# The next head pair's table written by ScalarE in five parts, and another order of near pieces

### Which function is being tuned?

```python
q, k, v = shape(ln(x) @ wq), shape(ln(x) @ wk), shape(ln(x) @ wv)
scores = jnp.einsum('bhqd,bhkd->bhqk', q, k)
scores = scores + compute_bias(rel_bias, s, s)      # by bucket of key - query
attn = jax.nn.softmax(scores, axis=-1)
out = jnp.einsum('bhqk,bhkd->bhqd', attn, v)        # then @ wo
x = x + layernorm(out @ wo)
x = x + layernorm(moe(ln(x)))                       # 8 experts, gelu, top 2 gates
```

### What was edited?

The pieces of the first chunk of a batch are sorted so that near ones stand last among those that are not in pairs, and those of the last chunk so that near ones stand first. VectorE no longer writes the table of the next pair inside the loop; ScalarE writes it with five instructions at steps (slot, step) (6, 12), (6, 13), (7, 0), (7, 1) and (7, 3). VectorE waits for it at the first near piece of the next pair's first slot, and for the far constants at that slot's last piece. The first pair's table is still written by VectorE, ahead of the loop.

```diff
--- before.py
+++ after.py
@@ -101,7 +101,15 @@
                     pairs += [(t, even, "less"), (t, even, "pair")]
                     plain = [kc for kc in plain if kc not in (even, even + 1)]
             rest += [(t, kc, "single") for kc in plain]
+    if c == 0:
+        rest.sort(key=lambda piece: piece[2] == "near")
+    if c == CHUNKS - 1:
+        rest.sort(key=lambda piece: piece[2] != "near")
     return rest[:1] + pairs + rest[1:]
+
+
+FIRST_NEAR = min(u for u, piece in enumerate(piece_plan(0)) if piece[2] == "near")
+TABLE_AT = {(6, 12): "shift", (6, 13): 0, (7, 0): 1, (7, 1): 2, (7, 3): 3}
 
 
 def piece_of(c, u):
@@ -895,6 +903,23 @@
                                          rowc[64 * h:64 * h + 32, 0:QT].unsqueeze(2).broadcast_to((32, QT, 128)), ACT.Copy,
                                          scale=farv[64 * h:64 * h + 32, 0, bass.ds(2 * pair + h, 1)]).then_inc(far_set, 1)
 
+            def next_table(i, part):
+
+
+                if part == "shift":
+                    act.wait_ge(t2_in, 16 * (i + 2))
+                    act.wait_ge(m_far, (i + 1) * SLOTS)
+                    nc.scalar.activation(tab[:, :, 3:6, :], t2f[:, :, :].rearrange("p h (n u) -> p h n u", u=128), ACT.Copy).then_inc(tab_set, 1)
+                    return
+                h = part % 2
+                one = farv[:, 1, bass.ds(2 * i + 2 + h, 1)]
+                if part < 2:
+                    nc.scalar.activation(tab[:, h, 6:9, :].rearrange("p n u -> p (n u)"), ones[:, 0:1].broadcast_to((128, BAND)), ACT.Copy,
+                                         scale=one).then_inc(tab_set, 1)
+                else:
+                    nc.scalar.activation(mpart[:, :, h, :, :, 1].rearrange("p c t k -> p c (t k)"),
+                                         rowc[:, 11:SEL].rearrange("p (c n) -> p c n", c=CHUNKS), ACT.Copy, scale=one).then_inc(far_add, 1)
+
             def rise_of_piece(G, g, u):
                 if piece_of(g % CHUNKS, u)[2] == "less":
                     act.wait_ge(pre_ready, G * PIECES + u + 1)
@@ -1035,6 +1060,8 @@
                     if s == 4 and g == SLOTS - 1 and not last:
                         act.wait_ge(st_ready, i * STEPS + (SLOTS - 1) * TT)
                         far_rows(i + 1, 0)
+                    if (g, s) in TABLE_AT and not last:
+                        next_table(i, TABLE_AT[g, s])
                     if s == INV_AT:
                         high_inverse(G)
                     if s == HIGH_AT:
@@ -1495,10 +1522,9 @@
                     if not has_piece(g, s, last):
                         return
                     ahead, u = piece_at(s)
-                    if u == 0 and g == SLOTS - 2:
-                        dve.wait_ge(m_col, G + 2)
-                        pair_table(i + 1, i + 1)
+                    if g + ahead == SLOTS and u == FIRST_NEAR:
                         dve.wait_ge(tab_set, 3 * i + 6)
+                    if g + ahead == SLOTS and u == PIECES - 1:
                         dve.wait_ge(far_add, 2 * i + 4)
                     piece_max(G + ahead, (g + ahead) % SLOTS, u)
```

### Where does the old version spend its time?

How to read it: one execution, slowest core, us unless ns; L and a number is a source line. 1 busy time by engine, 2 the same in 40 slices (tenths; PEclk the granted TensorE clock), 3 DMA queues, 4 the chain that set the end, 5 groups by cost and what they waited for, 6 DMA issues and landing times.

```text
span 3131.6 us, 56771 instructions
## 1 busy us (share of the span) xinstructions
PE 2860.9 (91%) x18785; PEld 1056.0 (34%) x18785; DVE 1894.2 (60%) x4727; ACT 1647.3 (53%) x2139; POOL 2277.1 (73%) x1033
## 2 busy tenths in 40 slices
PE   3499999999999999999999989999999999997887
PEld 1133333333333333333333333333333333322343
DVE  5565656566566656566556556565656656576676
ACT  2255555554555555554555545555555555556566
POOL 0088878888788878887888878887888888887100
PEclk9699999999999999999999999999999999999999
DMA  7000000000000000000000000000000000100001
GB/s 159 17 1 2 2 2 19 1 2 2 19 1 2 1 2 19 1 2 2 19 2 2 1 19 1 2 2 1 19 1 2 2 8 1 55 1 1 28 1 54
DMA packets 45691, 37.36 MB, mean 12 GB/s; under 512 B 21510, under 2 KB 43782, under 8 KB 45366
## 3 DMA queue, kind: packets, MB, share of 16 engines
q1 hardware_dynamic: 45366, 33.34, 4.1%
HBM read 28.39 MB, written 11.34 MB: 13 GB/s over the span
## 4 chain that ended last, share of the span: by engine, by line
PE 57%; issue 17%; DVE 15%; ACT 7%; DMA 1%; SPq 1%; DVEq 0%; ACTq 0%; POOL 0%; POOLq 0%
PE po L609 20%; PE st L579 17%; PE pre L591 6%; PE pm L547 4%; ACT prob L888 4%; DVE mpart L1238 3%; PE st L809 3%; DVE st L1255 3%; PE pm L639 3%; PE pm L553 2%; DVE pre L1235 2%; PE pm L618 1%; ACT o L921 1%; DMA t_scratch<-w_scratch 1%; ACT qk L869 1%
## 5 line engine op out<-in xcount | busy, mean ns | idle before, releaser
L519 POOL TENSOR_TENSOR acc<-acc,prob 128x1024 f32<-128x1024 f32 x896 | 2116.8, 2362 | 470.7 <-ACT prob L888 429.8
L888 ACT ACTIVATE prob<-st 128x1024 f32<-128x1024 f32 x1024 | 1016.0, 1021 | 1014.2 <-DVE st L1255 733.0
L609 PE MATMUL po<-prob,v 128*64 128x512 f32 x4096 | 994.9, 606 | 0.0
L579 PE MATMUL st<-qk 64*128 64x512 f16 x6144 | 843.4, 381 | 20.3 <-ACT prob L888 17.3
L1230 DVE CUSTOM_DVE_ANT_0 pre<-pre,ew 128x512 f32<-128x512 f32 x448 | 300.8, 713 | 587.1 <-issue 587.1
L1235 DVE CUSTOM_DVE_ANT_0 pre<-pre,tab 128x512 f32<-128x512 f32 x704 | 475.8, 716 | 107.8 <-issue 106.7
L579 PEld LDWEIGHTS st<-qk 64*128 64x128 f16 x6144 | 295.0, 95 | 350.7 <-ACT prob L888 58.4
L591 PE MATMUL pre<-qk 64*128 64x512 f16 x1600 | 312.7, 387 | 94.1 <-DVE mpart L1238 35.3
L609 PEld LDWEIGHTS po<-prob,v 128*64 128x64 f32 x4096 | 248.9, 136 | 439.2 <-issue 369.6
L579 PE MATMUL st<-eq,ek 64*128 64x512 f16 x2048 | 392.9, 380 | 0.0
L1238 DVE TENSOR_REDUCE mpart<-pre 128x2 f32<-128x1024 f32 x224 | 274.0, 1223 | 115.9 <-PE pre L591 112.9
(11 more groups left out here) (186 smaller groups left out, 2367.9 us busy)
## 6 DMA issues: line engine op xcount, KB each, us to landing
t_scratch<-w_scratch SPq DMA_DIRECT2D x2, 3072.0 KB
inv_r<-inv SPq DMA_DIRECT2D x260, 1.0 KB, 1.7
y<-x SPq DMA_DIRECT2D x2, 2048.0 KB, 11.6
qk<-x SPq DMA_DIRECT2D x8, 512.0 KB, 5.8
out<-qk SPq DMA_DIRECT2D x8, 512.0 KB, 3.8
w<-w_pairs SPq DMA_DIRECT2D x8, 384.0 KB, 3.8
t2f<-t_scratch SPq DMA_DIRECT2D x8, 384.0 KB, 4.6
t<-t_scratch SPq DMA_DIRECT2D x8, 384.0 KB, 3.2
```

What stands on the lines that cost most here:

```text
L519: nc.gpsimd.tensor_tensor(acc[g % 2][:, :, :], a, prob[:, n % RING, :, :], ALU.add).then_inc(sum_p, 1)
L579: last = nc.tensor.matmul(st[:, 2 * (n % 2) + h, :], w[64 * h:64 * h + 64, :], t[64 * h:64 * h + 64, :], start=(r == 0), stop=(r == len(te ...
L609: last = nc.tensor.matmul(po[64 * h:64 * h + 64, :], v[:, g // CHUNKS, j, 64 * h:64 * h + 64], prob[:, n % RING, h, :], start=(s == 0), st ...
L888: nc.scalar.activation(prob[:, n % RING, :, :], st[:, 2 * (n % 2):2 * (n % 2) + 2, :], ACT.Exp).then_inc(exp_done, 1)
```

### What were the times without the change?

| | |
|---|---|
| time, median of 3 runs | 3138.8 us (3134.37 to 3140.66) |
| the profiled execution's own time | 3133.59 us |
| its span | 3131.6 us |
| TensorE (PE) busy | 2860.9 us, 91% |
| VectorE (DVE) busy | 1894.2 us, 60% |
| ScalarE (ACT) busy | 1647.3 us, 53% |
| GpSimd (POOL) busy | 2277.1 us, 73% |
| chain that ended last, by engine | PE 57%, issue 17%, DVE 15%, ACT 7% |

### What happened to the run time?

The edit saved 1.1% of the run time.

The changed kernel takes 3105.57 us (median of 4 runs, 3101.29 to 3107.89) against 3139.4 us (3134.37 to 3140.66) of the kernel before: ratio 0.9894, 95% interval [0.9877, 0.9911], 34 us less. The forecast was 3105 us.

The account below looks back on a forecast made before the run. TensorE was taken to bound the kernel where the change acts, held up by VectorE at one place per head pair. Sum: 3138.8 - 42 + 8 = 3105 us, range 3092 to 3121.

Parts of the forecast that it names:

- The gain of 42 us: Two two-step stretches around the table writes: 9.50 + 6.60 - 10.1 = 6.0 us excess, once for each of seven tables.
- The reason for the wait: Seventh query slot: the near first piece needs the table, its score bank comes free late, TensorE idles 4.29 us.
- The writes' length: VectorE's writes in the seventh slot: copy 1.46 us, first fill 2.50 us, second 0.41 us.
- The slow clock: Stretch after the wait: 6.60 us at a granted clock of 0.74; the slow clock goes with the excess.
- ScalarE's price of 8 us: Five added ScalarE instructions, 2.0 us a pair; 1.2 us a pair charged for the first two before a "less" rectification.
- The order of pieces: First and last chunks: the new order keeps every operation and only shifts it by steps; charged nothing.
- the 8 us of uncertainty: Some 8 us of uncertainty for the new order of pieces, over 32 slots.
- The feared slower outcome: End of first chunk: five near pieces beside VectorE's band additions cost 51 us, about 3156 us; slower: 0.05.

### Why was the prediction right, and which of its steps were not?

**The main cause.** The kernel became faster because VectorE, which takes its instructions in order, no longer writes the next pair's table between the last piece of one slot and the first of the next (a piece is a block of scores whose row maxima VectorE finds). With those writes left out of the kernel before (and the waits for them), and the old order of pieces kept, it took 3101.2 us against 3136.97 us: 35.8 us, about 5.1 us in each of seven pairs. The prediction named this place. That its total, 3105 us, came within a microsecond of the measured 3105.57 us is in part luck: one of its terms was 6 us too large, and some 5 us that the new order brings were not in its sum.

**The gain of 42 us was too large.** The prediction looked at the two two-step stretches around the writes, 9.50 and 6.60 us long, set their undisturbed length at 10.1 us and so the excess at 6.0 us a pair. In the changed kernel they take 10.40 us, so 5.7 us less. The writes by themselves are worth less still, 5.1 us a pair and 36 us in all: without them slot 6, which had the writes, is 5.43 us shorter, but slot 7 behind it is 0.35 us longer.

**The reason for the wait was not quite the one given.** The prediction said that TensorE waits because the first piece is a near one and needs the table. With the new order alone, a single piece in front and the writes where they were, the kernel took 3133.23 us and TensorE still waited 4.13 us in a pair. Without the writes TensorE had no idle time behind the near piece in front. What held TensorE's bank was VectorE's program order: a single piece behind the writes came as late as a near one, and so did the band addition behind that piece, for which ScalarE waited. By its code the new order gives ScalarE time until the table is needed; ScalarE's writes in the old order were not tried.

**The writes' length was taken as VectorE's work; most of it was waiting for GpSimd.** The copy took 1.46 us and the first fill 2.50 us, but 0.56 and 0.41 us in the table written ahead of the loop, before GpSimd's additions: 3.0 us of waiting in 4.5 us. With all five writes put in other forms (the copy and the fills as maxima over one element, the small multiplications with their accumulator written out), still on VectorE and at the same place, they took 2.3 us and the kernel 3120.2 us against 3136.93 us: 16.7 us, nearly half of what leaving them out brings. The Trainium skill, page "SBUF — State Buffer", section "Who interferes with whom", says that VectorE's copies and multiplications by a scalar may use a pair of ports that they share with GpSimd, which one of the two engines holds for a whole instruction, and that reductions and the form that writes out its accumulator don't; by that rule the first kind waits here and the second doesn't, and the traces agree: 2.50 us against 0.54 us for 384 columns.

**Another place on VectorE hardly helped.** With the writes on VectorE one step later, in its idle time, and in the new order of pieces, they took 7.3 us instead of 4.5 us, because three of them and not two had to wait for an addition of GpSimd, and the kernel took 3132.21 us against 3136.97 us. So this place alone doesn't bring the gain. Five parts on VectorE at the places that ScalarE uses, and the forms that don't wait at a later place, were not tried; how much of the gain needs the change of engine stays open.

**The slow clock went with the wait, as forecast.** In the stretch behind the wait the granted clock was 0.74 before, a mix of the lower level of 1.2 GHz and the upper one of 2.4 GHz, and is 1.00 now, the upper one throughout; TensorE had stood idle 4.29 us before it fell. What the clock is worth shows in the kernel whose five writes don't wait for GpSimd: TensorE idles 2.03 us in each of the seven pairs, the granted clock of the 4.7 us behind it was 0.64 to 0.66 in three of them and 1.00 in the other four, and slot 6 took 46.2 to 46.7 us in the three and 45.5 us in the four. From this, some 1 us of the 5.1 us is an estimate for the clock's share.

**ScalarE's price of 8 us was right in sum and wrong in its parts.** Leaving its writes out of the changed kernel brought 9.1 us (3096.44 us); by the timelines it is 1.25 us in each of seven pairs. The mechanism is the one forecast: the writes stand right before the rectification of a "less" piece, and TensorE's next piece waits for it. But it happens twice in a pair, 0.68 us behind the first two writes and 0.58 us behind the third and fourth, where the prediction charged 1.2 us to the first two alone. The five writes take 2.7 us (0.83, 2 x 0.60, 2 x 0.34), not the estimated 2.0 us: in proportion to columns the short ones come out too cheap. From 384 to 64 columns the length falls by 0.26 us only.

**The order of pieces is worth a little, and was charged nothing.** With the writes still on VectorE it gave a ratio of 0.9991 [0.9982, 1.0001], some 3.7 us that are not clear of the noise. With the writes left out in both orders the kernel took 3101.2 us in the old and 3096.44 us in the new one, 4.8 us less; these intervals overlap too, but the timelines agree: slots 2 and 3 together are 0.28 us shorter, slots 6 and 7 together 0.5 us. So a near piece in front does cost a little. This lies within the 8 us of uncertainty that the prediction gave the order. The new order in the last chunk moved no step by more than a hundredth of a microsecond. The feared slower outcome, five near pieces in a row costing 1.6 us a slot, didn't happen: the slots that handle them became 0.10 us longer at most.

Set beside each other the terms are -36 us for the writes, -5 us for the order once they are gone, and +9 us for ScalarE, -32 us in all, against the 34 us [28, 39] that the ratio's interval of 0.9877 to 0.9911 gives. The three lead from one kernel to the next and so must add up; the 2 us between 32 and 34 us lie between two medians of the kernel before, 3136.97 and 3139.4 us.

### What carries over to other kernels?

Before an instruction is moved off an engine, compare its length with the same instruction's length elsewhere in the trace, and look at what the neighbours do meanwhile: 2.50 us beside 0.41 us was the sign of a wait here, and the wait followed the writes to the other place on that engine. Beside GpSimd's unbroken additions, the copy and the multiplications became cheap on VectorE only in other forms. And the move to ScalarE, which had 47% idle time, was not free (9.1 us): look at which instruction behind the new one another engine is waiting for.

### What did the runs show of the hardware that was not expected?

A VectorE instruction of 64 columns that takes 0.24 us alone took 2.19 to 2.33 us behind GpSimd's additions, as long as one of 768 columns (2.12 us): the size of the instruction hardly counts, the rest of the addition does. The held instructions ended 0.04 to 0.42 us behind the end of an addition. Several of them in a row waited for the next addition each: three took 2.12, 2.51 and 2.33 us. GpSimd loses little by it: three additions took 7.40 us with two such instructions in between, and 7.21 us with VectorE writing in the other forms.

The multiplication that also writes out its accumulator took 0.27 us for 64 columns, with 0.09 us for reading the accumulator, and did not wait, where the plain one takes 0.24 us alone.

TensorE's clock was low not only behind each of the seven waits of 4.29 us. In the kernel whose five writes don't wait for GpSimd, the wait is 2.03 us, and the granted clock of the 4.7 us behind it was 0.64 to 0.66 in three pairs of seven; in the seventh the six score matmuls right behind it took 1.49 us, where 0.81 us is usual. In the other four pairs the same wait was followed by a clock of 1.00, as here in the fourth:

```profile
1470.86 0.39 PE L592 MATMUL pre<-ew,qk 64*128 64x512 f16 x2 [2.02 <-DVE mpart L1237]
1471.09 0.81 PE L580 MATMUL st<-qk 64*128 64x512 f16 x6
```

So one and the same idle time is followed by either level. Behind the changed kernel's waits of 0.5 us for ScalarE's rectification the clock stayed at the upper level.
